# Per-head loads and stores of an attention + mixture-of-experts kernel regrouped: queries and keys as pairs, sums and denominators in one tensor

### What is the reference?

```python
def attention(xn):                       # b, s, d = 2, 1024, 512; H, HD = 16, 32
    q, k, v = split(xn @ qkv_w.T + qkv_b)
    scores = einsum('bqhd,bkhd->bhqk', q, k) / sqrt(HD) + slopes * (key - query)
    attn = softmax(where(causal, scores, -1e9))
    return einsum('bhqk,bkhd->bqhd', attn, v).reshape(b, s, d) @ out_w.T + out_b

def experts(xn):                         # E, K, I = 32, 8, 192
    probs = softmax(xn @ router_w.T)
    rw, sel = top_k(probs, K); rw = rw / sum(rw)
    return sum over e of (silu(xn @ w_gate[e]) * (xn @ w_up[e])) @ w_down[e] * (weight of e)

xn = layernorm(x)
out = x + attention(xn) * silu(experts(xn))
```

### Which lines change?

Queries and keys move to one DRAM tensor of the form [D, 4, T], with the two parts of each at fixed places, so that a query part and a key part of a head come by one DMA into neighbouring halves of a tile: three loads in place of six. Sums and denominators share a DRAM tensor [H, HD + 1, T] and leave by two stores in place of four. They are read back as one load of the denominators, first, into 16 partitions x 2048 (before: 128 x 256), and 16 loads of the sums, one for each head, in place of a single one. The tile of the denominators moves into the free space of the values' tile.

```diff
@@ -53,11 +53,14 @@
     qkvw_t = qkv_w.rearrange("(r p) d -> p r d", p=P)
     outw_t = out_w.rearrange("(r p) d -> p r d", p=P)
 
-    qk_dram = nc.dram_tensor("qk_parts", [2, 2 * D, T], F16, kind="Internal").ap()
-
-
-    o_dram = nc.dram_tensor("o_sums", [D, T], F32, kind="Internal").ap()
-    den_dram = nc.dram_tensor("o_dens", [H, T], F32, kind="Internal").ap()
+
+
+    qk_dram = nc.dram_tensor("qk_parts", [D, 4, T], F16, kind="Internal").ap()
+    QK_AT = ((1, 0), (2, 3))
+
+
+
+    o_dram = nc.dram_tensor("o_sums", [H, HD + 1, T], F32, kind="Internal").ap()
     rden_dram = nc.dram_tensor("o_rdens", [H, T], F32, kind="Internal").ap()
 
     x_tab = nc.dram_tensor("x_parts", [T, 2 * D], F16, kind="Internal").ap()
@@ -114,8 +117,6 @@
         small = sb("small", [P, 4, NT])
         top8 = sb("top8", [P, NT, 8])
         mn = sb("mn", [P, QT])
-        NR = H * T // P
-        rden = sb("rden", [P, NR])
         ident16 = sb("ident16", [P, P], F16)
         identh = sb("identh", [P, P], F16)
         later = sb("later", [P, P], F16)
@@ -218,13 +219,12 @@
         cmp_e = v_flat[0:1, 0:NB * (E - 1)].rearrange("p (b e) -> p b e", b=NB)
 
         at = 0
-        qs, ks, pr, alibi = [], [], [], []
+        qks, pr, alibi = [], [], []
         for i in range(2):
-            v, at = carve(at, [P, S], F16); qs.append(v)
-            v, at = carve(at, [P, S], F16); ks.append(v)
+            v, at = carve(at, [P, 2, S], F16); qks.append(v)
         for i in range(2):
-            qs.append(qk23[:, 2 * i * S:(2 * i + 1) * S])
-            ks.append(qk23[:, (2 * i + 1) * S:(2 * i + 2) * S])
+            qks.append(qk23[:, 2 * i * S:(2 * i + 2) * S].rearrange("p (a k) -> p a k", a=2))
+        qs, ks = ([qk[:, i, :] for qk in qks] for i in range(2))
         for i in range(2):
             v, at = carve(at, [P, S]); alibi.append(v)
         tb, at = carve(at, [P, S])
@@ -253,6 +253,7 @@
 
         rb = [v_flat[:, i * D:(i + 1) * D].rearrange("p (c k) -> p c k", c=C) for i in range(4)]
         xr = [v_flat[:, i * D:(i + 1) * D] for i in range(4, 8)]
+        rden = v_flat[0:H, 8 * D:8 * D + T]
 
         at = 0
         ya = []
@@ -393,7 +394,7 @@
                 sp.sem_inc(qk_st[s], 16)
             for s in range(2):
                 sp.sem_inc(out_st[s], 16)
-                sp.sem_inc(o_st[s], 64)
+                sp.sem_inc(o_st[s], 32)
             for i in range(4):
                 sp.sem_inc(x16_st[i], 16)
 
@@ -429,7 +430,7 @@
                 r, g = i % 8, i // 8
                 sp.wait_ge(qkf_free, i + 5)
                 for j in range(2):
-                    sp.dma_start(qk_dram[j, r * P:(r + 1) * P, g * NTOK:(g + 1) * NTOK],
+                    sp.dma_start(qk_dram[r % 4 * P:(r % 4 + 1) * P, QK_AT[r // 4][j], g * NTOK:(g + 1) * NTOK],
                                  qk_p[j][i % 4]).then_inc(qk_st[i % 4], 16)
 
             for t in range(4):
@@ -464,22 +465,18 @@
 
                 row, b = (g * 2 + PAIR[l][0]) * HD, PAIR[l][1]
                 tok = slice(b * S, (b + 1) * S)
-                for k, j in enumerate((0, 0, 1)):
-                    sp.dma_start(qs[l][HD * k:HD * (k + 1), :],
-                                 qk_dram[j, bass.ds(row, HD), tok]).then_inc(qk_in[l], 16)
-                for k, j in enumerate((0, 1, 0)):
-                    sp.dma_start(ks[l][HD * k:HD * (k + 1), :],
-                                 qk_dram[j, bass.ds(row + D, HD), tok]).then_inc(qk_in[l], 16)
+                for k, (jq, jk) in enumerate(((0, 0), (0, 1), (1, 0))):
+                    a, b_ = QK_AT[0][jq], QK_AT[1][jk]
+                    sp.dma_start(qks[l][HD * k:HD * (k + 1), :, :],
+                                 qk_dram[bass.ds(row, HD), a:b_ + 1:b_ - a, tok]).then_inc(qk_in[l], 16)
 
             def store_head(h, b):
                 tok = slice(b * S, (b + 1) * S)
                 sp.wait_ge(o_out, h * 2 + (b + 2))
-                o_ = o_dram[bass.ds(h * HD, HD), tok].rearrange("d (i two q) -> d i two q", two=2, q=P)
-                den_ = den_dram[bass.ds(h, 1), tok].rearrange("d (i two q) -> d i two q", two=2, q=P)
+                o_ = o_dram[bass.ds(h, 1), :, tok].rearrange("h d (i two q) -> (h d) i two q", two=2, q=P)
                 for odd in range(2):
-                    sums = o_sb[b].rearrange("d (i q) -> d i q", q=P)[VW * odd:VW * odd + HD + 1, :, :]
-                    sp.dma_start(o_[:, :, odd, :], sums[0:HD, :, :]).then_inc(o_st[b], 16)
-                    sp.dma_start(den_[:, :, odd, :], sums[HD:HD + 1, :, :]).then_inc(o_st[b], 16)
+                    sp.dma_start(o_[:, :, odd, :], o_sb[b].rearrange("d (i q) -> d i q", q=P)[VW * odd:VW * odd + HD + 1, :, :])\
+                        .then_inc(o_st[b], 16)
 
             def load_weights(e, i):
 
@@ -543,10 +540,11 @@
             halves_made(HEADS)
             store_head(H - 1, 1)
             for b in range(B):
-                sp.wait_ge(o_st[b], 64 * H + 64)
-
-            sp.dma_start(o_T, o_dram.rearrange("(c p) t -> p c t", p=P)).then_inc(ot_ld, 16)
-            sp.dma_start(rden[:, :], den_dram.rearrange("h (a k) -> (h a) k", k=NR)).then_inc(den_ld, 16)
+                sp.wait_ge(o_st[b], 32 * H + 32)
+
+            sp.dma_start(rden, o_dram[:, HD, :]).then_inc(den_ld, 16)
+            for h in range(H):
+                sp.dma_start(o_T[h * HD % P:h * HD % P + HD, h * HD // P, :], o_dram[h, 0:HD, :]).then_inc(ot_ld, 16)
 
             sp.wait_ge(o_out, HEADS + 1)
             for i in range(2):
@@ -570,7 +568,7 @@
                 load_slot(E // WSLOTS, s)
 
             sp.wait_ge(rden_ok, 1)
-            sp.dma_start(rden_dram.rearrange("h (a k) -> (h a) k", k=NR), rden[:, :]).then_inc(rden_st, 16)
+            sp.dma_start(rden_dram, rden).then_inc(rden_st, 16)
             sp.wait_ge(rden_st, 16)
 
             def load_early(g, q):
@@ -704,7 +702,7 @@
 
                 i = QT - 1 - k
                 if k == 0:
-                    pe.wait_ge(qk_in[l], g * 96 + 96)
+                    pe.wait_ge(qk_in[l], g * 48 + 48)
                 pe.wait_ge(s_free, n * QT + (k if k > QT // 2 else k + 1))
                 keys = (i + 1) * P
                 for a in range(0, keys, 512):
@@ -1321,7 +1319,7 @@
 
             def take_output(n, h, b):
                 dve.wait_ge(pv_done, n * QT + (QT + 2))
-                dve.wait_ge(o_st[b], h * 64 + 64)
+                dve.wait_ge(o_st[b], h * 32 + 32)
                 dve.tensor_copy(o_sb[b], bank[:, 6 + b, :]).then_inc(o_out, 1)
 
 
@@ -1412,14 +1410,14 @@
             take_hidden(0, 0)
             four_blocks(0, first=True)
             dve.wait_ge(den_ld, 16)
-            dve.reciprocal(rden[:, :], rden[:, :]).then_inc(rden_ok, 1)
+            dve.reciprocal(rden, rden).then_inc(rden_ok, 1)
             with dve.Fori(0, NB // 4 - 2) as g:
                 four_blocks(g + 1)
             four_blocks(NB // 4 - 1, tail=True)
 
 
             dve.wait_ge(const_ld[2], 16)
-            dve.wait_ge(ot_ld, 16)
+            dve.wait_ge(ot_ld, 16 * H)
             dve.wait_ge(y_ok, NB + 2)
             for s in range(2):
                 dve.wait_ge(y_st[s], NB // 2 * 16)
```

### What does the profiler show before the change?

The page is one execution under the profiler, slowest core; times in us unless marked ns, Lnnn a source line. Parts: engine busy times, 40 slices in busy tenths (PEclk is TensorE's granted clock), DMA queues, the critical chain, the costliest instruction groups (busy, mean ns, idle before and its releaser), DMA issues.

```text
span 1311.4 us, 32168 instructions
## 1 busy us (share of the span) xinstructions
PE 1162.7 (89%) x8902; PEld 670.7 (51%) x8903; DVE 830.4 (63%) x2104; ACT 688.0 (52%) x1240; POOL 821.1 (63%) x672
## 2 busy tenths in 40 slices
PE   4889998888888888969999999999999999998555
PEld 3454335555555555535555555555555555555122
DVE  5537848888888888835555555555555555555677
ACT  2554207887788788864444444444444444443121
POOL 5644736888888888665666666666666665765000
PEclk9998999999999999989999999999999999999799
DMA  8348306988998898858899998989989898876675
GB/s 314 138 138 294 105 7 205 266 261 260 256 271 253 254 274 261 263 162 255 200 209 229 224 217 216 222 184 209 226 199 231 200 217 212 157 138 98 167 235 189
DMA packets 160808, 275.87 MB, mean 210 GB/s; under 512 B 22400, under 2 KB 89344, under 8 KB 156544
## 3 DMA queue, kind: packets, MB, share of 16 engines
q1 hardware_dynamic: 120832, 191.36, 46.1%
q0 software_dynamic: 39936, 84.05, 33.3%
HBM read 164.74 MB, written 110.40 MB: 210 GB/s over the span
## 4 chain that ended last, share of the span: by engine, by line
PE 71%; DVE 11%; issue 8%; DMA 4%; SPq 3%; ACT 1%; POOL 1%; DVEq 1%; ACTq 0%; POOLq 0%
PE bank L642 40%; PE bank L755 8%; PE bank L806 6%; PE bank L713 5%; PE bank L838 3%; PE bank L839 3%; DVE scratch L1291 2%; PE bank L737 2%; PE bank L825 2%; PE bank L724 1%; DMA scratch<-y_sum 1%; SPq L582 1%; DVE rows_f L1306 1%; DMA scratch<-x_parts,tok_idx 1%; DVE mn L1291 1%
## 5 line engine op out<-in xcount | busy, mean ns | idle before, releaser
L642 PE MATMUL bank<-xT_all,scratch 128*128 x2400 | 470.7, 338 | 2.9 <-issue 0.8
L1597 POOL DMA_INDIRECT y_sum<-scratch,row_idx x160 | 253.1, 1582 | 166.3 <-DVE scratch L1394 74.6
L642 PEld LDWEIGHTS bank<-xT_all,scratch 128*128 128x128 f16 x2400 | 223.5, 98 | 132.3 <-issue 11.1
L1291 DVE CUSTOM_DVE_ANT_0 scratch<-bank,scratch 128x1024 f32<-128x1024 f32 (+7 forms) x256 | 191.4, 757 | 56.1 <-PE bank L713 49.6
L980 ACT ACTIVATE scratch<-bank,k_bias 128x1024 f32<-128x1024 f32 (+7 forms) x256 | 185.6, 738 | 71.4 <-PE bank L737 70.6
L755 PE MATMUL bank<-scratch 128*64 128x128 f32 (+3 forms) x960 | 200.5, 434 | 11.6 <-ACT scratch L980 10.5
L1372 DVE SCALAR_TENSOR_TENSOR scratch<-scratch,bank 128x192 f32<-128x192 f32 x160 | 56.6, 354 | 242.2 <-ACT scratch L1031 242.2
L1588 POOL DMA_INDIRECT scratch<-x_parts,tok_idx x160 | 160.7, 1005 | 54.1 <-issue 30.9
L1026 ACT ACTIVATE scratch<-bank 128x1024 f16<-128x1024 f16 x160 | 163.8, 1024 | 55.1 <-PE bank L806 46.4
L1551 POOL DMA_INDIRECT slot_list<-o_all x128 | 140.3, 1096 | 35.1 <-issue 35.0
L1566 POOL TENSOR_SCALAR wT<-wT 128x512 f32<-128x512 f32 x64 | 97.5, 1524 | 53.2 <-ACT xT_all L975 52.7
(11 more groups left out here) (165 smaller groups left out, 1710.9 us busy)
## 6 DMA issues: line engine op xcount, KB each, us to landing
w_parts<-xT_all SPq DMA_DIRECT2D x29, 1280.0 KB, 5.7
xT_all<-w_parts SPq DMA_DIRECT2D x29, 768.0 KB, 5.9
xT_all<-w_parts SPq DMA_DIRECT2D x29, 512.0 KB, 7.6
wT<-in_L_ffn_w_gate_dram SPq DMA_DIRECT2D x32, 384.0 KB, 6.4
wT<-in_L_ffn_w_up_dram SPq DMA_DIRECT2D x32, 384.0 KB, 7.1
y_sum<-scratch SPq DMA_DIRECT2D x4, 2176.0 KB, 8.9
qk_parts<-scratch SPq DMA_DIRECT2D x64, 128.0 KB, 1.9
wT<-in_L_ffn_w_down_dram SPq DMA_DIRECT2D x32, 256.0 KB, 7.2
```

What stands on the lines that cost most here:

```text
L642: ins = pe.matmul(o, aT(i), b(j), start=first and k == 0, stop=last and k == 2, **kw)
L1291: dve.tensor_tensor_reduce(tb[:, at_:at_ + keys], s_[:, 0:keys], alibi[hh][:, S - keys:S], -1.0 / SS, 3.0e38, ALU.add, ALU.min, mn[:, i:i ...
L1597: pool.indirect_dma_start(y_sum[b % 2], bass.IndirectOffsetOnAxis(ap=row_idx[:, b:b + 1].bitcast(U32), axis=0), ysb[b % 4], None, compute_ ...
```

### What were the times without the change?

| | |
|---|---|
| time before, median of 3 | 1311.74 us (1310.01 to 1313.84) |
| the profiled execution | 1313.34 us, span 1311.4 us |
| busy in the span | PE 1162.7 us (89%), DVE 830.4 (63%), POOL 821.1 (63%), ACT 688.0 (52%) |
| chain that ended last, by engine | PE 71%, DVE 11%, issue 8%, DMA 4% |
| its costliest lines | L642 40% (matmuls of the projections and experts), L755 8%, L806 6%, L713 5% |

### What was predicted before the run?

The prediction took engines waiting for each other to bound attention, and TensorE, 355.6 of 360 us busy, the expert blocks. Its sum was 1311.7 + 12.2 (reciprocal) + 0.8 (clock) - 0.5 (attention) = 1324.2 us, range 1318 to 1329 us.

### Faster or slower?

The kernel now needs 1.3% more time.

The kernel with the change takes 1328.07 us (median, 1327.26 to 1330.02) against 1310.88 us (1309.47 to 1313.84): a ratio of 1.0131, 95% interval 1.011 to 1.0152. It is slower by about 17 us. Its profiled execution took 1328.45 us, the span is 1326.3 us. The spans of the two traces differ by 14.9 us, less than the medians, since the profiled execution of the kernel before (1313.34 us) was 2.5 us above its median.

The account below looks back on a forecast made before the run.

Parts of the forecast that it names:

- nearly all: Expert blocks: VectorE's slack is short, so nearly all of the reciprocal's extra 12.2 us reaches TensorE and can't be caught up.
- the long reciprocal: Middle of the expert blocks: VectorE's inversion of 16 x 2048 denominators takes 13.9 us, 12.2 us more than before.
- a fall of TensorE's clock: Expert blocks: after about 10 us of idling TensorE's clock may fall, about 1 us more, 0.8 in the sum.
- the sign that the prediction read it from: Expert blocks: the old 1.74 us reciprocal already stretched the gap between x12 groups from 3.65 to 4.36 us.
- 0.5 us won: Attention: fewer loads and stores, which no engine waits for, win 0, at best a few us; 0.5 in the sum.
- The rival: Attention: freed issue slots and DMA engines start each of 32 heads 0.5 us earlier, some 16 us; about 1308 us; faster 0.05.

### Why was the prediction right, and where its sum was short?

**The main cause is the one forecast.** The prediction said that the denominators, read back as 16 partitions x 2048 in place of 128 x 256, make VectorE's reciprocal about eight times as long (13.9 us, 12.2 more), and that TensorE, which sets the pace of the expert blocks, would lose nearly all of it. It did: the long reciprocal is the main cause of the loss. Measured: the reciprocal takes 12.93 us in place of 1.74, TensorE stands idle for 9.23 us behind it, and the step from one block to the next grows by 10.8 us. With the denominators alone put back to 128 x 256, in the same tile, the changed kernel fell from 1328.07 to 1316.38 us, from 1.0131 to 1.0045 of the kernel before: 11.3 us of the 17. Both forms invert the same 32,768 numbers; the time follows the 256 or 2048 of each partition. The Trainium skill, "VectorE: DVE Perf Modes", section "First, the fixed hardware budget", counts the engine's resources per lane, one of 128 partitions. The trace agrees: on 16 partitions in place of 128 the same work took 12.93 us in place of 1.74.

**The slack and the clock.** The prediction counted 0.8 us for a fall of TensorE's clock after about 10 us of idling. After the 9.23 us the granted clock was down to its lower level, 1.2 GHz, for a moment (0.50 from 629.9 to 633.3 us): a matmul that takes 0.38 us took 0.63. That is about 1.4 of the 10.8 us. The other 9.4 are what reached TensorE of the 11.2 us by which the reciprocal grew; 1.8 went into VectorE's slack. So the prediction's 12.2 and 0.8 us were 9.4 and 1.4. In the kernel before VectorE had 1.73 us of idle time ahead of the next block, in the changed one none. So "nearly all" holds, but the sign that the prediction read it from doesn't. It took the step of 4.36 us between two blocks, where others take 3.65, for the work of the old reciprocal of 1.74 us. The same step takes no more, 4.41 us (from 614.24 to 618.65), where the reciprocal that begins in it is the long one, and in the kernel before steps of 4.17 and 4.64 us come with no reciprocal at all (from 626.08 and from 675.71 us).

**Attention gains nothing, as forecast.** The prediction argued that no engine waits there for the loads and stores that become fewer, and counted 0.5 us won for them. Attention takes 423.87 us, before 423.82. The rival, by which each of the 32 turns would start 0.5 us earlier, did not come.

**The term that is missing.** The prediction counted nothing for reading the sums back by 16 loads in place of one. It looked at where the load of the denominators lies in the queue, and didn't ask what SyncE does behind the read-back. It signals there that the first experts' weights are ready, and TensorE waits for that signal. With one load the signal came in time; with 16, issued one after the other in 8.2 us, TensorE waited 2.53 us for SyncE and, ahead of that, 2.86 us for gathered rows, and the first twelve matmuls of the first expert block, behind the turning of its rows, came 4.5 us late. It is the signal that sets this start: with the short reciprocal, and in the kernel before with only the 16 loads added, TensorE waited less than 0.6 us for those rows, and 5.17 and 6.25 us for SyncE. Read back by 16 loads with everything else as before the change, the kernel took 1315.3 against 1309.94 us, a ratio of 1.0054 (1.0033 to 1.0075). That agrees with the rest of the loss: the change with the short reciprocal stands at 1.0045 (1.0027 to 1.0063). So the sum is 11.3 us for the reciprocal and 5.9 for the 16 loads; the prediction had 13.0 and 0, less 0.5. That the 1328.07 us still lie within the range given, 0.9 us below its top, is partly luck: a third of the loss was not in the sum.

**What of the 16 loads costs.** Two things show in the traces, and the run times don't divide them well. One is the late signal: with the loads moved behind it, the wait for SyncE was gone and the median fell from 1328.07 to 1323.48 us, with intervals that overlap. The other is the traffic: from 584 to 604 us the DMA engines move 230 GB/s in all with the 16 loads, 323 with one load of the same 4 MB, and in some of the runs gathers of the first blocks come late. With the short reciprocal as well, moving the loads behind the signal left 1.004, and its trace had TensorE waiting 2.11 us for the third block's rows. From the end of attention to the last expert result, in one trace each, the kernel before takes 632.5 us and the changed one 648.7; with the loads behind the signal it is 645.3, with the short reciprocal 638.1, with both 635.3. By these the reciprocal costs about 10 us, the signal about 3, and 2.8 are left, which the traffic can explain; single traces don't make it more exact than that. Moved to 1084 us, with the short reciprocal kept, the loads left the start as before, but 13 blocks were finished from 1080 to 1140 us in place of 15, and the kernel took 1.0082 of the time before. The Trainium skill, "SBUF — State Buffer", section "Door 1: The DMA port swizzle (why `[64,N]` ≈ `[32,N]`)", says that a transfer to 32 partitions in a row reaches 8 of the 16 SBUF ports, one to 128 all of them. Each of the 16 loads fills 32 partitions, and the trace's 230 against 323 GB/s, which count all the traffic of the core, go the same way. No run here separates that from the smaller size of each load (256 KB), so it stays open.

### What carries over to other kernels?

When a layout becomes handier for a DMA, look at the engine that works on the tile next: the same numbers on an eighth of the partitions took it 7.4 times as long, and in a stage where another engine sets the pace the time that reached that engine wasn't caught up. When one DMA becomes many, read what the issuing queue does behind them, a signal above all, and what shares the DMA engines at that time. Fewer DMAs won nothing here in a stage where none of the long waits ends with one, though the DMA engines' busy share was 0.89.

### What did the runs show of the hardware?

The reciprocal's price is nearly all by the element: from 256 to 2048 in a partition it grows by 11.19 us, 6.2 ns for each, which leaves about 0.1 us of the 1.74 as a fixed part. This is an estimate from two lengths; it takes the number of partitions to cost nothing. While 4 MB were read back as 16 loads of 32 partitions, the DMA engines moved 230 GB/s in all and were counted fully busy (1.00); with a single load they moved 323 at a share of 0.91. So a higher busy share went with fewer bytes moved. The Trainium skill, "DMA: Bandwidth & Descriptors", section "Issuing engines are not separate DMA queues", says that DMAs started by ScalarE, SyncE or GpSimd run on the same 16 DMA engines and interleave. The trace agrees: with SyncE's 16 loads at 1084 us, GpSimd's waits for its own stores from 1080 to 1140 us rose from 10.2 to 22.4 us.
